# Keys and values of a graph transformer layer all formed in the second stage, and the edge table stored from GpSimd's queue in four spread parts

## The edit

The first stage forms no keys and values any more, and the second forms those of all 98 tiles, again in nine portions (10 or 11 tiles each, 4 before). The results of the tiles go through three buffers and three banks in place of two. The third weight load of the experts is put behind group 10's load in place of group 5's. The edge table's four parts, which SyncE's queue stored ahead of the tiles 80 to 83 between the stores of `y_tab`, are stored by GpSimd's queue, once the tiles 80, 83, 86 and 89 are reached.

```diff
-LATER = 9
-FROM = LATER * SUB
+KEYED = 9
+KEY_BUFS = 3
...
 # first stage, SyncE: loop over the tiles u
-                    if ETAB_AT <= u < ETAB_AT + 4:
-                        sp.wait_ge(coef_set, 1)
-                        p0, p1 = (u - ETAB_AT) * ETAB_ROWS, min((u - ETAB_AT + 1) * ETAB_ROWS, ROWS)
-                        sp.dma_start(etab[p0 * LIN:p1 * LIN, :].rearrange("(p k) c -> p (k c)", k=LIN),
-                                     lin3[p0:p1, :, :].rearrange("p k c -> p (k c)")).then_inc(etab_out, 16)
...
 # first stage, ScalarE
-                        if b == 0 and u >= FROM:
-                            act.wait_ge(z_done, u - FROM + 1)
-                            if u >= FROM + 2:
-                                act.wait_ge(kf_done, u - FROM - 1)
-                            act.activation(ek[:, h, :], zk[:, h, :], ACT.Exp)
-                            act.activation(rk[:, h, :], zk[:, h, :], ACT.Relu).then_inc(e_done, 1)
...
 # first stage, GpSimd
+                pool.wait_ge(coef_set, 1)
+                for i in range(4):
+                    pool.wait_ge(y_ev, YB * (ETAB_AT + 3 * i))
+                    p0, p1 = i * ETAB_ROWS, min((i + 1) * ETAB_ROWS, ROWS)
+                    pool.dma_start(etab[p0 * LIN:p1 * LIN, :].rearrange("(p k) c -> p (k c)", k=LIN),
+                                   lin3[p0:p1, :, :].rearrange("p k c -> p (k c)")).then_inc(coef_out, 16)
...
 # first stage, VectorE
-                    if u >= FROM:
-                        dve.wait_ge(proj_done, u - FROM + 1)
-                        if u >= FROM + 2:
-                            dve.wait_ge(kv_acc, u - FROM - 1)
-                        dve.tensor_tensor(zk[:, h, :], pproj[:, 0:C], bkv_sb[:, 0:C], ALU.add)
-                        dve.tensor_tensor(vx[:, h, :, 0:P], pproj[:, C:2 * C].rearrange("p (k n) -> p k n", k=KC),
-                                          bkv_sb[:, C:2 * C].rearrange("p (k n) -> p k n", k=KC), ALU.add
-                                          ).then_inc(z_done, 1)
-                    if u > FROM:
-                        features(u - 1)
...
 # first stage, TensorE
-                    if u >= FROM:
-                        if u > FROM:
-                            pe.wait_ge(z_done, u - FROM)
-                        in_parts(pproj[:, :], node_hi, node_lo, lambda k: wkv_hi[:, k, :], lambda k: wkv_lo[:, k, :]
-                                 ).then_inc(proj_done, 1)
...
-                    if u > FROM:
-                        kv_sum(u - 1)
...
 # second stage
+            def keys_of(p):
+
+                return range(-(-TILES_N * p // KEYED), -(-TILES_N * (p + 1) // KEYED)) if p < KEYED else range(0)
...
-                for d in range(2, LATER):
+                for d in range(2, SUPER):
                     load_xk(d)
-                    if d == 5:
+                    if d == 10:
                         sp.wait_ge(w_split_c, 1)
                         load_w(2, e_w3, 0)
...
                 def key_value(v):
                     dve.wait_ge(key_proj, v + 1)
-                    if v >= 2:
-                        dve.wait_ge(key_sum, v - 1)
-                    dve.tensor_tensor(zv[:, v % 2, :, 0:P], bank[KEY_BANK + v % 2][:, :].rearrange("p (k n) -> p k n", k=2 * KC),
+                    if v >= KEY_BUFS:
+                        dve.wait_ge(key_sum, v - KEY_BUFS + 1)
+                    dve.tensor_tensor(zv[:, v % KEY_BUFS, :, 0:P], bank[KEY_BANK + v % KEY_BUFS][:, :].rearrange("p (k n) -> p k n", k=2 * KC),
                                       bkv_sb[:, :].rearrange("p (k n) -> p k n", k=2 * KC), ALU.add).then_inc(key_z, 1)
...
                 for p in range(PARTS):
-                    if p < LATER:
-                        pe.wait_ge(xk_in[p % 2], 16 * (p // 2 + 1))
-                        for v in range(SUB * p, SUB * (p + 1)):
-                            key_product(v)
-                            if v >= 2:
-                                key_sum_of(v - 2)
-                    if p == LATER - 1:
-                        key_sum_of(FROM - 2)
-                        key_sum_of(FROM - 1)
+                    for v in keys_of(p):
+                        if v % SUB == 0:
+                            pe.wait_ge(xk_in[v // SUB % 2], 16 * (v // SUB // 2 + 1))
+                        key_product(v)
+                        if v >= 2:
+                            key_sum_of(v - 2)
+                    if p == KEYED - 1:
+                        key_sum_of(TILES_N - 2)
+                        key_sum_of(TILES_N - 1)
```

More of the change, by code:

```diff
@@ L98, in gps_layer @@
         ksum_h = sbuf(whole, "ksum_h", [P, KC, HEADS // KC])
-        kv_part = sbuf(whole, "kv_part", [P, KC * (P + 1)])
         kw_sb = sbuf(whole, "kw_sb", [P, KC, C])
@@ L121, in gps_layer @@
             xhl = sbuf(pa, "xhl", [P, 2, 2, KC, NS], F32R)
[L122 to L127, removed]
             yst = sbuf(pa, "yst", [P, 2, REL, C])
@@ L181, in gps_layer @@
             tb = [psum(pa, f"tb{k}") for k in range(KC)]
-            pproj, pkv, misc = (psum(pa, n) for n in ("pproj", "pkv", "misc"))
+            misc = psum(pa, "misc")
             yb = [psum(pa, f"yb{i}") for i in range(3)]
@@ L191, in gps_layer @@
                 sem(n) for n in ("var_ready", "std_ready", "nmr_ready", "xn_ready", "tr_done", "hi_set", "lo_set"))
-            proj_done, z_done, e_done, kf_done, kv_acc, kv_zero = (
-                sem(n) for n in ("proj_done", "z_done", "e_done", "kf_done", "kv_acc", "kv_zero"))
             y_mm, y_ev, w_hi_set, w_split = (sem(n) for n in ("y_mm", "y_ev", "w_hi_set", "w_split"))
@@ L203, in gps_layer @@
                                  "seg_set", "seg_out", "acc_done"))
-            flag_set, brute_used, brute_in, coef_set, etab_out = (
-                sem(n) for n in ("flag_set", "brute_used", "brute_in", "coef_set", "etab_out"))
+            flag_set, brute_used, brute_in, coef_set, etab_out, coef_out = (
+                sem(n) for n in ("flag_set", "brute_used", "brute_in", "coef_set", "etab_out", "coef_out"))
             dpad_out, tile_set, two_in, pad3_set = (sem(n) for n in ("dpad_out", "tile_set", "two_in", "pad3_set"))
@@ L214, in by_row @@
                 return a.rearrange("(p k) -> p k", k=LIN)
+            ETAB_AT, ETAB_ROWS = 80, 32
             M_BIAS, M_VMM, M_ROW, M_ENDS, M_WORST, M_FILL = 0, 1, 9, 10, 11, 12
@@ L273, in edge_loads @@
                                      pad3[:, :, :].rearrange("p k c -> p (k c)")).then_inc(etab_out, 16)
-                ETAB_AT, ETAB_ROWS = 80, 32
                 store_xt(0)
@@ L302, in _ @@
                     sp.wait_ge(x_out[i], 16 * ((SUPER + 1 - i) // 2))
-                sp.wait_ge(etab_out, 16 * 5)
+                sp.wait_ge(etab_out, 16)
+                sp.wait_ge(coef_out, 16 * 4)
             @block.scalar
@@ L473, in relation @@
                     dve.tensor_tensor(wr_lo[two], wr_raw[two], wr_hi[two].bitcast(F32), ALU.subtract).then_inc(w_split, 1)
[L475 to L479, removed]
                 def turned(n, out_ap, in_ap):
@@ L744, in edges @@
                             last.then_inc(coef_set, 1)
-                dve.memset(vx[:, :, :, :], 1.0)
-                dve.memset(zero[:, :], 0.0).then_inc(kv_zero, 1)
                 statistics(0)
@@ L759, in _ @@
                     s, t = u // SUB, u % SUB
-                    h = u % 2
-                    if u >= FROM:
-                        dve.wait_ge(proj_done, u - FROM + 1)
-                        if u >= FROM + 2:
-                            dve.wait_ge(kv_acc, u - FROM - 1)
-                        dve.tensor_tensor(zk[:, h, :], pproj[:, 0:C], bkv_sb[:, 0:C], ALU.add)
-                        dve.tensor_tensor(vx[:, h, :, 0:P], pproj[:, C:2 * C].rearrange("p (k n) -> p k n", k=KC),
-                                          bkv_sb[:, C:2 * C].rearrange("p (k n) -> p k n", k=KC), ALU.add
-                                          ).then_inc(z_done, 1)
-                    if u > FROM:
-                        features(u - 1)
                     if s + 1 < SUPER:
@@ L783, in _ @@
                         with_bias(s + 1)
-                features(TILES_N - 1)
-                dve.wait_ge(kv_acc, TILES_N - FROM)
-                dve.tensor_copy(kv_part[:, :], pkv[:, 0:KC * (P + 1)])
             @block.tensor
@@ L804, in in_parts @@
                     return last
[L806 to L812, removed]
                 def edges(u):
@@ L853, in edges @@
                         last.then_inc(misc_full, 1)
-                pe.wait_ge(kv_zero, 1)
-                pe.matmul(pkv[:, 0:2 * (P + 1)], zero[:, 0:P], zero[:, :], start=True, stop=True)
                 pe.wait_ge(ident_set, 2)
@@ L864, in _ @@
                     node_hi, node_lo = (lambda k: xhl[:, s % 2, 0, k, nodes]), (lambda k: xhl[:, s % 2, 1, k, nodes])
-                    if u == FROM:
-                        pe.wait_ge(wkv_split, 1)
-                    if u >= FROM:
-                        if u > FROM:
```

(75 more changed lines are left out.)

## The computation

```python
xn = _layernorm(x)
# graph part: mean over (relation, dst) of x[src] * w, then one weight matrix per relation
msg = xn[src] * edge_weight[:, None]
seg = edge_type * N + dst
h = segment_sum(msg, seg) / maximum(segment_sum(1, seg), 1)[:, None]
gnn = einsum('rnc,rco->no', h.reshape(R, N, C), weight) + xn @ root + bias
# attention part: linear, over all nodes
q = elu(xn @ wq + bq) + 1
k = elu(xn @ wk + bk) + 1
v = xn @ wv + bv
kv = einsum('lhd,lhe->hde', k, v)
k_sum = sum(k, axis=0)
mix = (einsum('lhd,hde->lhe', q, kv) / (einsum('lhd,hd->lh', q, k_sum) + 1e-6)) @ wo + bo
x = x + gnn + mix
# experts: router, three layers each, the two best of six
x = x + _ffn(_layernorm(x), ...)
```

## Where the time went without the edit

| what | value |
| --- | --- |
| time, median of 3 runs | 3082.94 us (3079.39 to 3083.47) |
| span of the profiled execution | 3794.0 us |
| TensorE busy (PE) | 3135.5 us, 83% |
| VectorE busy (DVE) | 2199.8 us, 58% |
| ScalarE busy (ACT) | 1775.4 us, 47% |
| GpSimd busy (POOL) | 1732.2 us, 46% |
| bytes moved by DMA | 456.67 MB, mean 120 GB/s |
| first stage, from the timeline | 0 to about 745 us |
| second stage, from the timeline | about 745 to 935 us |

### Its profile

The page is one execution under the profiler, slowest core; times in us unless marked ns, Lnnn a source line. Parts: engine busy times, 40 slices in busy tenths (PEclk is TensorE's granted clock), DMA queues, the critical chain, the costliest instruction groups (busy, mean ns, idle before and its releaser), DMA issues.

```text
span 3794.0 us, 47322 instructions
## 1 busy us (share of the span) xinstructions
PE 3135.5 (83%) x16709; PEld 2680.4 (71%) x16710; DVE 2199.8 (58%) x5382; ACT 1775.4 (47%) x3422; POOL 1732.2 (46%) x1696
## 2 busy tenths in 40 slices
PE   7999998866877788787887787887878778788788
PEld 5888886745766777666776666776667667676678
DVE  4497552236655576555665556655566545665566
ACT  4455554414543455443554344544455434454355
POOL 0000000055555656556565565555656556655550
PEclk9999999978988899888898898989989889898899
DMA  7665555553333323333233332333323333233320
GB/s 256 253 259 205 200 215 196 192 198 111 91 98 100 101 86 96 94 101 97 84 96 93 96 100 81 98 98 97 99 81 98 97 97 96 81 95 97 97 75 12
DMA packets 179902, 456.67 MB, mean 120 GB/s; under 512 B 46660, under 2 KB 104986, under 8 KB 159473
## 3 DMA queue, kind: packets, MB, share of 16 engines
q0 software_dynamic: 80352, 219.14, 19.8%
q1 hardware_dynamic: 97118, 232.64, 17.0%
q10 hardware_dynamic: 2196, 1.86, 0.2%
HBM read 296.03 MB, written 158.29 MB: 120 GB/s over the span
## 4 chain that ended last, share of the span: by engine, by line
PE 46%; another core or an unknown queue 11%; DVE 10%; issue 8%; ACT 4%; DVEq 1%; SPq 0%; DMA 0%; ACTq 0%
PE bank L1694 29%; PE acc L1751 6%; PE acc L1757 5%; DVE row_lo L1425 4%; PE acc L1694 2%; PE acc L1766 2%; ACT h_hi L1253 2%; ACT bank L1254 1%; DVE h_lo L1533 1%; DVE y L1575 1%; DVE sel L1408 1%; PE bank L1721 1%; DVE hot_r L1417 1%; PE bank L1740 1%
## 5 line engine op out<-in xcount | busy, mean ns | idle before, releaser
L1183 POOL DMA_INDIRECT ring<-y_tab,tab x1666 | 1717.5, 1031 | 1209.9 <-PE acc L1751 465.1
L1253 ACT ACTIVATE h_hi<-bank,bias_t 128x512 fp32r<-128x512 f32 (+1 forms) x600 | 410.6, 684 | 603.6 <-PE bank L1694 302.0
L1533 DVE TENSOR_TENSOR h_lo<-bank,h_hi 128x512 fp32r<-128x512 f32 (+1 forms) x600 | 390.6, 677 | 366.6 <-ACT bank L1254 295.4
L803 PE MATMUL yb<-wr_hi,xhl 128*128 128x512 f32 x1568 | 514.2, 400 | 26.6 <-ACT yst L363 24.6
L1751 PE MATMUL acc<-ring,sel 128*128 128x256 f32 x1150 | 315.0, 431 | 189.7 <-DVE sel L1408 170.1
L1240 ACT ACTIVATE row_hi<-ring,tab 128x256 fp32r<-128x256 f32 x1091 | 451.1, 515 | 24.1 <-remote 16.5
L1425 DVE SCALAR_TENSOR_TENSOR row_lo<-ring,tab,row_hi 128x256 fp32r<-128x256 f32 x1091 | 447.8, 478 | 5.9 <-ACT row_hi L1240 5.0
L1694 PE MATMUL bank<-ew_hi,h_hi 128*128 128x256 f32 x1176 | 357.4, 304 | 90.5 <-issue 71.3
L1751 PEld LDWEIGHTS acc<-ring,sel 128*128 128x128 f32 x1150 | 245.8, 220 | 239.2 <-DVE sel L1408 178.8
L1694 PE MATMUL bank<-ew_hi,h_lo 128*128 128x256 f32 x1176 | 341.9, 291 | 62.5 <-issue 62.5
L1254 ACT ACTIVATE bank<-bank,bias_t 128x512 f32<-128x512 f32 (+1 forms) x600 | 393.0, 655 | 0.0
(11 more groups left out here) (280 smaller groups left out, 5718.8 us busy)
## 6 DMA issues: line engine op xcount, KB each, us to landing
y_tab<-yst SPq DMA_DIRECT2D x97, 1024.0 KB, 3.9
ring<-y_tab,tab POOLq DMA_INDIRECT x1666
xt_tab<-xhl SPq DMA_DIRECT2D x25, 1024.0 KB, 4.0
xc<-xt_tab SPq DMA_DIRECT2D x25, 1024.0 KB
x<-x_tab SPq DMA_DIRECT2D x49, 256.0 KB
xs<-in_x SPq DMA_DIRECT2D x24, 512.0 KB, 6.0
x_tab<-xs SPq DMA_DIRECT2D x24, 512.0 KB, 5.0
out<-y SPq DMA_DIRECT2D x24, 512.0 KB
```

Of the source, the lines that this page charges most:

```text
L803: last = pe.matmul(out_ap, a, b, start=(i == 0), stop=(i == len(parts) - 1))
L1183: pool.indirect_dma_start(out=out_ap, out_offset=None, in_=y_tab[:, :], in_offset=bass.IndirectOffsetOnAxis(ap=idx_ap, axis=0)).then_inc(s ...
L1253: act.activation(dest[:, m, 0:W], b[:, 0:W], ACT.Relu, bias=bias)
L1533: gone(dve.tensor_tensor(lo_[:, m, 0:W], bank[plan[kind, (e, m)][0]][:, 0:W], hi[:, m, 0:W].bitcast(F32), ALU.subtract))
```

## On the chip

The kernel needs nearly the same time, 0.47% less.

The changed kernel takes 3065.39 us (median of 6 runs, 3062.74 to 3074.58) and the kernel before 3082.76 us in the same comparison: 17.4 us less, ratio 0.9953, 95% interval 0.994 to 0.9966.

The account below looks back on a forecast made before the run. The prediction took TensorE to set the pace of both touched stages. It summed -115 + 115 - 12 (idle filled) - 12 (stores) + 2 to about -22 us, so 3060 us, range 3032 to 3094.

Parts of the forecast that it names:

- The edge table's stores: First stage, between the tiles' stores: moving them to GpSimd's queue, spread out, should return about 12 us.
- The keys' balance: 62 tiles' keys and values at 1.85 us each: 115 us leaves the first stage, 115 us comes to the second.
- idle time of the second stage filled by the longer portions: Second stage: 10 or 11 tiles a portion and three buffers fill TensorE's short waits, 10 to 15 us back.
- VectorE's limit in the first stage: Edge work: tiles follow faster, VectorE at 42.91 of 50 us nears its limit for a few tiles, costing 0 to 5 us.
- The strongest way to the other side: First stage paced by stores or VectorE; a third of 115 us not returned, about 3095 us; chance of slower 0.17.

## Looking back

### Why the prediction held, and which of its steps did not

The time forecast was 3060 us with a range of 3032 to 3094 us, and 3065.39 us was measured, 17.4 us less than before. The main cause of the gain is the store of the edge table's fourth part: its 29 rows had gone out on one of the 16 DMA engines and held up the stores behind them. With the edge table's half of the change alone the kernel took 3065.41 us. The move of the keys, most of the diff, gives nothing. That the number came so close is in part luck, since two errors went opposite ways: the forecast took 12 us for the stores, which gave 16.2, and 10 us for the keys' move (12 for idle time filled, 2 lost again), which gave none.

**The edge table's stores: right in direction, too small, and for another reason.** The forecast took 12 us for it. Moved alone, it made the kernel 16.2 us faster (3081.57 to 3065.41 us), as fast as the whole change. The forecast read the hole behind tile 80 as the stores standing between the tiles' stores, to be cured by another queue and by spreading. The crowding is not the cause, and spreading does not cure it; the other queue does, for a reason that the forecast did not have. The 125 rows of the table are stored in parts of 32, 32, 32 and 29 rows. From SyncE's queue the part with 29 rows went out on one of the 16 DMA engines: while TensorE stood still the DMA share was 0.06 to 0.07 at 25 to 29 GB/s, and 543.8 KB at 27 GB/s take about 20 us. The tiles' stores issued behind it landed late (up to 22.1 us after issue, 3.9 us in the median); each should have a share on that engine too, which no run shows engine by engine. So both buffers for a tile's products (`yst`) stayed full, ScalarE, which fills them, waited 19.73 us, TensorE 15.0 us, and its granted clock fell to 0.50 (1.2 of 2.4 GHz) for a while. Two kernels show that it is the 29 rows. With the parts spread over ten tiles but still on SyncE's queue, and all keys in the second stage, the hole moved behind the fourth part and stayed (3086.86 us). With SyncE's queue, the parts close together, and 32 rows in the fourth, it was gone (3065.55 us, though 56 KB more are written).

The Trainium skill, page "DMA: Bandwidth & Descriptors", section "Why a DMA increments its semaphore by 16 and not by 1", states this split: a DMA issued by SyncE uses the largest number of engines up to 16 that divides the slowest dimension of both sides, so 32 rows give 16 and 29 give 1. The trace agrees with it, by the DMA share of one sixteenth. The same section says that on trn2 GpSimd's queue gives some direct copies all 16 engines, with the number of partitions for each rounded up. For the 29 rows here the trace fits that: from GpSimd's queue they landed after 8.0 us, which is close to 70 GB/s and over twice what the one engine moved, and there was no hole.

**The keys' balance: the large terms cancel, as forecast.** The forecast let the keys of 62 tiles leave the first stage and come back in the second at 1.85 us each. That price was right: 1.84 us in the chain after, and the first stage's period of four tiles fell from 30.62 to 23.26 us, which is 1.84 us a tile. The 62 tiles should take 114 us from one stage to the other. With the edge table on GpSimd's queue in both kernels, the first stage lost 108.3 us (731.2 to 622.9) and the second gained 111.1 (133.0 to 244.1).

**The step that failed: idle time of the second stage filled by the longer portions.** The second stage forms the keys in nine portions, of 4 tiles before and of 10 or 11 now, and the forecast counted 10 to 15 us of TensorE's idle time back for this. At most 3 us came back (114 - 111.1), and by TensorE's idle time in the stage nothing: 30.4 us with 36 tiles' keys and 30.9 us with 98. The waits between the portions did shrink, by 9.9 us (for the gathered rows, `row_lo`, 8.9 to 2.1 us; for the keys and values with their bias, `zv`, 3.1 to 0). But the first portion has 11 tiles now and waits 8.3 us for a third group of nodes, whose load is issued right behind 3 MB of expert weights, and the waits for the keys' features grew from 11.6 to 14.5 us. That the weights are what delays the load follows from the order of issue; no run loads the nodes first. The third buffer, which the forecast mentioned only in passing, is needed to reach even zero: with two buffers and all else as changed the kernel took 3082.95 us, 17.6 us more.

**VectorE's limit in the first stage: not reached; something else took 5.8 us.** The forecast allowed 0 to 5 us, for VectorE in the edge work, at 42.91 of 50 us. Its fullest stretch is an earlier one, 200 to 300 us, with 94.40 of 100 us in the changed kernel and 93.18 before, and TensorE was busy for all of it. Yet the first stage lost 5.8 us less than 62 x 1.84 = 114.1 us, and 5.4 us of that is idle time of TensorE (27.5 us with the keys in the stage, 33.0 without). It came in three places. Behind the one store of 781.2 KB of `seg_tab` at 436.6 us TensorE waited 2.1 us, where in the slower rhythm it did not wait at all (20.00 of 20 us busy from 498 to 518 us of the kernel before), and its granted clock was 0.50 from 453 to 455 us. A wait that ends at 65.7 us took 5.1 us in place of 2.7; in the kernel with 32 rows in the fourth part, whose first stage is as long, it took 2.6, so this can be a difference between executions. The last 0.9 us fell after 480 us. The store of `seg_tab` has 125 rows. From 504 to 506 us of the kernel before, 10 us after its issue, the DMA share was 0.31 to 0.32, which would fit five of 16 engines; no run changes its rows.

**The strongest way to the other side** was a first stage paced by its stores once the keys are out, at 3095 us. Its number was close to what one half shows: with the keys moved and the edge table still on SyncE's queue the kernel took 3094.27 us, 12.7 us slower than before. But the mechanism was another, so the closeness is chance. The pace of the ordinary stores of 1 MB was no limit (TensorE 60.00 of 60 us busy at 299 GB/s, from 520 to 580 us of the changed kernel); it was the same store of 29 rows, behind which TensorE now waited 22.0 us.

One more reading went wrong without harm. The trace of before that the forecast was read from showed the second stage about 30 us too long; in a second trace of the same kernel VectorE's 33.5 us there are gone. The forecast had left that gap out of its sum.

### What to carry to other kernels

Look at the DMA share in the stretch where all engines stand still: 0.06 means one of 16 engines, and then look for a transfer whose number of rows the engines cannot share. Here 32 rows in place of 29 were enough, although 56 KB more were written, and the last part of a table cut into equal parts is where such a number hides. A few rows can be written twice, after the earlier part has landed. When a change has two halves, time each alone: here the small one gives all, and the large one moves 110 us of TensorE's work from one stage that it bounds to another that it bounds too.

### What the runs showed of the hardware that was not expected

- A store of 29 rows (543.8 KB) from SyncE's queue ran at 25 to 29 GB/s, with a DMA share of one engine in 16; 32 rows (600 KB) from the same queue landed in 7.9 us, and 29 rows from GpSimd's queue in 8.0 us.
- Such a store holds up the later stores of the same queue although 15 engines are free: ScalarE waited 19.73 us for stores of 1,024 KB that otherwise landed in a median of about 4 us.
- TensorE stopped at 633.2 us of the kernel before. Its granted clock was 0.70 from 635 to 640 us, 0.50 from 640 to 650 us and 0.60 from 650 to 655 us, after it had taken up work at about 648 us. From 650 to 655 us 17 matmuls were done, against 24 in the next 5 us at clock 1.00.
